# Second attention: the key's part of the decay exponent as ScalarE's bias

**Profiler page.** How to read it: one execution, slowest core, us unless ns; L and a number is a source line. 1 busy time by engine, 2 the same in 40 slices (tenths; PEclk the granted TensorE clock), 3 DMA queues, 4 the chain that set the end, 5 groups by cost and what they waited for, 6 DMA issues and landing times. The chain is left out here.

```text
span 703.8 us, 10764 instructions
## 1 busy us (share of the span) xinstructions
PE 550.6 (78%) x3879; PEld 436.7 (62%) x3879; DVE 464.5 (66%) x964; ACT 242.6 (34%) x430; POOL 317.3 (45%) x317
## 2 busy tenths in 40 slices
PE   3788899998986598776889999466589897578761
PEld 2666677787873476564668888344467676456540
DVE  4787775357353547978856988866657657446677
ACT  3355444222211555441213333222223332354330
POOL 6563311446549105544827864663316634401112
PEclk9999999999998589996889999658779997699995
DMA  9970000002101000000231440010001000000001
GB/s 162 301 168 19 24 2 1 23 23 68 46 1 45 1 1 1 1 3 22 53 75 46 114 120 22 24 45 0 1 0 46 1 0 1 0 1 2 1 3 60
DMA packets 9188, 26.87 MB, mean 38 GB/s; under 512 B 1968, under 2 KB 2736, under 8 KB 7856
## 3 DMA queue, kind: packets, MB, share of 16 engines
q1 hardware_dynamic: 9136, 26.19, 14.3%
HBM read 25.13 MB, written 1.05 MB: 37 GB/s over the span
## 5 line engine op out<-in xcount | busy, mean ns | idle before, releaser
L578 PE MATMUL ps<-arena,whi 128*128 128x512 f32 x464 | 166.6, 422 | 6.0 <-DVE tmpf L1810 4.0
L1401 POOL TENSOR_TENSOR arena<-tmpf,arena 128x512 fp32r<-128x512 f32 x58 | 76.9, 1327 | 152.7 <-ACT arena L960 152.7
L960 ACT ACTIVATE tmpf<-ps 128x512 f32<-128x512 f32 (+1 forms) x122 | 79.4, 651 | 148.3 <-PE ps L578 99.9
L578 PEld LDWEIGHTS ps<-arena,whi 128*128 128x128 f32 x464 | 93.6, 202 | 26.5 <-issue 4.4
L609 PE MATMUL ps<-whi,arena 128*128 128x256 f32 x464 | 94.2, 301 | 13.1 <-POOL arena L1401 13.1
L578 PE MATMUL ps<-arena,wlo 128*128 128x512 f32 x232 | 95.6, 412 | 0.0
L609 PEld LDWEIGHTS ps<-whi,arena 128*128 128x128 f32 x464 | 77.9, 198 | 19.4 <-POOL arena L1401 17.0
L1286 POOL TENSOR_TENSOR rstd<-ve,half 128x2 f32<-128x2 f32 x32 | 22.9, 714 | 106.0 <-DVE ve L1537 99.7
L609 PE MATMUL ps<-wlo,arena 128*128 128x256 f32 x232 | 67.3, 290 | 0.0
L1810 DVE SCALAR_TENSOR_TENSOR tmpf<-tmpf,ps 128x512 f32<-128x512 f32 x42 | 28.8, 685 | 48.1 <-ACT tmpf L960 37.0
L1374 POOL TENSOR_TENSOR wlo<-raww,whi 128x768 fp32r<-128x768 f32 x29 | 57.9, 1996 | 2.4
(11 more groups left out here) (249 smaller groups left out, 1194.3 us busy)
## 6 DMA issues: line engine op xcount, KB each, us to landing
raww<-in_wff SPq DMA_DIRECT2D x29, 384.0 KB, 3.0
rawk<-in_k SPq DMA_DIRECT2D x32, 128.0 KB, 8.3
rawk<-in_k SPq DMA_DIRECT2D x16, 256.0 KB, 5.0
x<-in_x SPq DMA_DIRECT2D x4, 256.0 KB, 8.8
ctx<-in_ctx SPq DMA_DIRECT2D x1, 1024.0 KB, 12.0
ctxT<-in_ctxT SPq DMA_DIRECT2D x1, 1024.0 KB, 12.2
out<-x SPq DMA_DIRECT2D x4, 256.0 KB, 2.3
cb<-in_cb SPq DMA_DIRECT2D x1, 640.0 KB, 13.0
```

The source lines that it names most:

```text
L578: mm = pe.matmul(ps[:, bank, :], wt[:, w % WR, col + k * P:col + (k + 1) * P], xt[:, k, hh * HALF:(hh + 1) * HALF], start=n == 0, stop=n == 5)
L960: return nc.scalar.activation(out_, in_, func, **kw).then_inc(*tick)
L1401: nc.gpsimd.tensor_tensor(hlo[:, i % 3, :], tmpf[:, 2 + i % 2, :], hhi[:, i % 3, :].bitcast(F32), ALU.subtract).then_inc(*s.h_lo.tick(part ...
```

**Old kernel.**

| what | before |
|---|---|
| median time of three runs | 708.21 us |
| the profiled execution's own time | 705.69 us |
| its span | 703.8 us |
| TensorE (PE) busy | 550.6 us, 78% |
| VectorE (DVE) busy | 464.5 us, 66% |
| ScalarE (ACT) busy | 242.6 us, 34% |
| GpSimd (POOL) busy | 317.3 us, 45% |

**Task.**

```python
log_f = jax.nn.log_sigmoid(fg)                 # F: its running sum
log_f_cum = jnp.concatenate([zeros, jnp.cumsum(log_f, axis=2)], axis=2)
fg_mat = log_f_cum - jnp.transpose(log_f_cum, (0, 1, 3, 2))
log_fg = jnp.where(ltr, fg_mat[:, :, 1:, 1:], -jnp.inf)
log_D = log_fg + jnp.transpose(ig, (0, 1, 3, 2))
max_log_D = jnp.max(log_D, axis=-1, keepdims=True)
D = jnp.exp(log_D - max_log_D)
C = qk * D
normalizer = jnp.maximum(jnp.abs(C.sum(-1, keepdims=True)), jnp.exp(-max_log_D))
h = jnp.einsum('bhst,bhtd->bhsd', C / (normalizer + EPS), vh)
...
```

**Patch.**

`stA` is gone, and with it its copy on ScalarE, its operation on VectorE and two matmuls a pair. `a` is transposed once ahead of the pairs into a new tile `aT` (two transposes into bank 3 and a copy by ScalarE), so that a key lies on a partition. The one exponential of 128x512 a pair becomes four of 128x128, one for each tile of keys and head, with a column of `aT` as bias.

```diff
-        stacks = sb("stacks", [P, 2, C], F32R)
+        stacks = sb("stacks", [P, C], F32R)
+        aT = sb("aT", [P, TB, P])
...
-        stA, stG = stacks[:, 0, :], stacks[:, 1, :]
+        stG = stacks[:]
...
                 bank_read[2] = s.E_done.at()
+                free(3)
+                for kt in range(TB):
+                    mm = pe.transpose(ps[:, 3, kt * P:(kt + 1) * P], rows[:, 4, kt * P:(kt + 1) * P], ident)
+                mm.then_inc(*s.pe_aT.tick())
+                bank_read[3] = s.aT_done.at()
...
-                    for kt in range(TB):
-                        pe.matmul(whole[:, kt, :, :], stA[:, kt * P:(kt + 1) * P],
-                                  ohr[:, b * H + 2 * pair:b * H + 2 * pair + 2].unsqueeze(2).broadcast_to([P, 2, P]),
-                                  start=kt == 0, stop=False, skip_group_check=True)
                     for o in range(2):
                         c = b * H + 2 * pair + o
                         pe.matmul(whole[:, :, o, :], ohr[:, c:c + 1].broadcast_to([P, P]),
-                                  stG.rearrange("p (t q) -> p t q", t=2), start=False, stop=False,
+                                  stG.rearrange("p (t q) -> p t q", t=2), start=o == 0, stop=False,
                                   skip_group_check=True)
...
-                for bank in (3, 6, 7):
+                for bank in (6, 7):
                     free(bank)
...
-                act_op(stA, rows[:, 4, :], copy, s.a_step.tick("sa"), scale=role("m1"))
                 act_op(stG, rows[:, 5, :], copy, s.a_step.tick("sg"), scale=role("n1"))
                 act.wait_ge(*s.pe_E.at())
                 act_op(rows[:, 6:8, :].rearrange("p a s -> p (a s)"), ps[:, 2, :], exp, s.E_done.tick())
+                act.wait_ge(*s.pe_aT.at())
+                act_op(aT[:].rearrange("p t c -> p (t c)"), ps[:, 3, 0:S], copy, s.aT_done.tick())
+                act.wait_ge(*s.aT_done.at())
...
-                            act_op(tmpf[:, i % 5 + 1, :], ps[:, 2 + pair % 2, :], exp, s.p_done.tick(2, b, pair))
+                            for n in range(4):
+                                kt, c = n // 2, 32 * b + 2 * pair + n % 2
+                                ins = nc.scalar.activation(tmpf[:, i % 5 + 1, n * P:(n + 1) * P],
+                                                           ps[:, 2 + pair % 2, n * P:(n + 1) * P], exp,
+                                                           bias=aT[:, kt, c:c + 1])
+                            ins.then_inc(*s.p_done.tick(2, b, pair))
...
-                link(V.scalar_tensor_tensor(stA, a, role("m2"), stA.bitcast(F32), AL.mult, AL.add))
```

More of the change, by code:

```diff
@@ L259, in flamingo @@
             pe_tw twT_done pe_g pe_u pe_bc bc_sb th_done a1_done h_done u_done h_hi h_lo pe_down pe_gate gate_done
-            pe_E E_done nat_copied ks_done pe_kv kv_done pe_hoff nat_done c_done var_done prep tgd zeroed
+            pe_E pe_aT aT_done E_done nat_copied ks_done pe_kv kv_done pe_hoff nat_done c_done var_done prep tgd zeroed
             biased q3_st x_hi x_lo reps_done pe_s3 r3_done pe_r3 v3_done wq_done pe_wmax wmx pe_wbc pe_wT wT pe_qT qT q_done q_pool""".split()
```

**Estimate beforehand.** It took TensorE to bound batch 0 and VectorE the later batches, with ScalarE about half idle. Terms: -0.4 ahead, -2.1 batch 0, +3.4 exposed pairs, +0.4 tail = +1.3 us, giving 709.5 us, range 704.0 to 717.0.

**After the run.** Change in run time: +0.75%.

| what | before | after |
|---|---|---|
| median time | 710.86 us (16 runs, 706.34 to 713.82) | 715.86 us (16 runs, 711.81 to 720.60) |
| ratio to before | 1 | 1.0075, 95% interval 1.0049 to 1.0101 |
| the profiled execution's time / span | 705.69 / 703.8 us | 715.81 / 713.8 us |
| ScalarE busy over the span | 242.6 us | 258.5 us |

The kernel became slower by 5.3 us (0.0075 x 710.86; 3.5 to 7.2 by the interval), within 1% of before. The two profiled executions are 10 us apart, so the traces show the mechanism and not the exact size; a second trace of each kernel was taken for that reason.

The account below looks back on a forecast made before the run.

Parts of the forecast that it names:

- a pair's exponentials take 0.65 us longer: Second attention, ScalarE: one exponential of 0.597 us becomes four of 0.31 us each, about 1.25 us, 0.65 us more.
- most of it is hidden behind VectorE's work of the batch before: Later 24 pairs: VectorE is mostly behind with the previous batch's normalisation, waiting for ScalarE only 6.4 us over 23 pairs.
- about 3.4 us shows in the later 24 pairs: Pairs after batch 0: 8 exposed pairs, each product 0.43 us later, lose 3.4 us.
- a third of the pairs is exposed: Later 24 pairs: a third taken as exposed to the later product, 8 x 0.43 = 3.4 us lost.
- VectorE is the limit in these batches: Batches after batch 0: VectorE limits at 16.20 of 18 us busy, with TensorE at 14.01.
- in batch 0 TensorE is the limit: Batch 0: TensorE 16.72 of 18 us busy at clock 0.84, so its saving counts: 8 x 0.26 = 2.1 us gained.
- about 0.4 us is won ahead of the pairs: Ahead of the loop: a ScalarE copy and VectorE operation leave, two transposes and a copy come; 0.4 us won or nothing.
- the tail adds 0.4 us: After the last pair of the second attention: the later product adds 0.4 us.
- The strongest way to the other side: ScalarE's in-order queue: 21 us more work delays query and output copies, about 720 us; slower by over 1% given 0.21.
- exposure at the product: Each pair's product in the second attention: 0.43 us later where nothing hides it; 32 pairs bound the loss at about 14 us.

**Why the prediction missed its sum.**

The second attention runs 32 pairs of heads in four batches of eight, 0 to 3. "The multiply" is VectorE's product of a pair's scores with its exponential, and a boundary is the time from a batch's last multiply to the first of the next.

The main cause of the loss is that the product of each pair waits for four exponentials (1.14 us) where it waited for one (0.60 us). It is shown: with one exponential a pair and the matmuls still gone (the key's part of the exponent left out), the kernel took 706.44 us, ratio 0.9932, against 715.86 us, 1.0075, after the change. With that one exponential and two spare ScalarE copies behind it, so that ScalarE was as busy as after the change (258.4 against 258.5 us of the span), it took 707.14 us, ratio 0.9948. So the lateness of the result costs, and the load on ScalarE does not measurably. Nor does the granted clock explain it: with four exponentials and the two matmuls put back, the mean over 12 runs was 0.891, the same as with the spare copies, and the kernel took 715.38 us, ratio 1.0062, some 8 us more. What ScalarE gave out late, TensorE and VectorE couldn't make good, though both were idle at times: the multiply waits for the exponential, and the score bank of two pairs later waits for the multiply.

The prediction was 709.5 us, a sum of +1.3 us on 708.21 us, with a range of 704.0 to 717.0; the time was 715.86 us and the loss by the ratio 5.3 us. The range held the time and the path was the right one, but the sum was a quarter of the loss. Of the 6.4 us between forecast and time, 2.7 us are the kernel before itself, whose median of 16 runs was 710.86 us and not the 708.21 us of the first three. The rest is the change. Step by step:

- That a pair's exponentials take 0.65 us longer: they take 0.54 us longer (0.60 to 1.14 us). The price came from ScalarE operations of 128x128 that read SBUF and start 0.29 us apart; these read PSUM and start 0.26 us apart. The page "ScalarE: Activation LUTs" of the Trainium skill, in the section "What ACT_TABLE_LOAD costs", has an activation with a per-partition bias at 280 ns + 0.833 ns a column, and 93 ns less without the pointer. It would give 387 ns for 128 columns and 613 ns for the old 512; the traces show 368 and 597, so they agree within 5%. By the page's figures, an estimate, most of a 128-column operation is the fixed part; the traces fit, as operations of half the columns started 0.20 us apart and not 0.13. How much of the 0.54 us is the cut and how much the operand per partition was not measured apart.
- That most of it is hidden behind VectorE's work of the batch before, and that about 3.4 us shows in the later 24 pairs: from the first multiply of batch 1 to the last of batch 3 the traces show 52.4 and 53.7 us before, 57.9 and 55.1 after. The means differ by 3.5 us. The size held, but two traces of the same kernel are up to 2.8 us apart, and that a third of the pairs is exposed was a guess that no trace confirms, so luck has a part in it. Within a batch, from first multiply to last, the means show 1.0 us more in batch 1, 0.3 in batch 2 and 1.0 in batch 3, and the two boundaries 1.2 together. At clock 1.00 a boundary took 0.6 us more with four exponentials than with one (5.7 against 5.1 us). That VectorE is the limit in these batches was read from one stretch, busy 16.20 of 18 us; in the stretches beside it it was 14.38 and 13.82.
- **The step that failed: that in batch 0 TensorE is the limit, so that the late exponential fits the gaps and two saved matmuls a pair win 2.1 us.** From the first multiply of batch 0 to the first of batch 1 it was 22.7 us in both traces before, and 22.3 and 22.4 after: 0.4 us won. TensorE was busy 16.42 of 18 us there after the change and 16.72 before, though with 131 matmuls against 145; its granted clock in the stretch was 0.78 and not 0.84. It also waited longer for VectorE's copy of the fourth group of queries (the two lines below). And the late exponential takes back what the matmuls give: with one exponential and the matmuls gone the same stretch took 21.7 us, and with the spare copies behind it 20.6 (one trace each), 1.0 and 2.1 us less than before. With four exponentials and the matmuls put back it took 22.3 us, no more than without them.
- That about 0.4 us is won ahead of the pairs: from VectorE's operation that starts the exponents of the gates to the first multiply it was 5.6 us before and 5.4 after, 0.2 us, although the first product then already waits for four exponentials. With one exponential it is 4.8 us.
- That the tail adds 0.4 us: from the last multiply to VectorE's next addition to x it was 12.7 us in both traces before and 13.1 in both after. But with the matmuls put back it was 12.1 us and with one exponential 12.9, so this 0.4 us can't be laid to the exponentials.
- The strongest way to the other side was ScalarE's in-order queue, up to 720 us. The test with spare copies speaks against that mechanism. The time came from the other one that the prediction had, exposure at the product.

The waits of TensorE's score matmuls for the query copy (line waited for, us, times, longest), before and after, 238 to 264 us:

```profile
PE ps L671 <- DVE arena L1558: 2.1, 1, 2.1
```

```profile
PE ps L677 <- DVE arena L1567: 2.7, 1, 2.7
```

A busy share of 16.7 in 18 us was read as "TensorE is the limit". But in the same stretch of the kernel before, 246 to 264 us, VectorE waited 9.3 us for ScalarE's result:

```profile
L1962 DVE SCALAR_TENSOR_TENSOR tmpf<-ps,tmpf 128x512 f32<-128x512 f32 x7 | 4.8, 692 | 9.3 <-ACT tmpf L960 9.3
```

So the round trip through the three engines has to be asked for as well as TensorE's share. On that round trip the change adds 0.54 us and takes 0.22. That this sets the pace of batch 0 is a reading that fits the stretches above; no trace follows it pair by pair.

Three things stay open. The pairs and what lies directly ahead of them account for 3.1 - 0.2 = 2.9 us of the loss in the means of two traces each; the runs give 3.5 to 7.2 us. The same traces are, in the means, 1.5 us apart already ahead of the pairs and 2.3 us apart behind them, in code that the change doesn't touch, and the traces of the experiments scatter there by as much. How much of that belongs to the change was not settled. Nor was the part of the clock: its mean over the runs fell from 0.898 before to 0.885 after the change and to 0.870 with eight exponentials, while it was 0.896 with one, so the late exponential may cost in part by way of it. And removing the two matmuls (with the copy and the operation that made their operand) is worth 0.0068 x 711 = 4.8 us beside one exponential, but the two matmuls nothing measurable beside four (ratio 1.0062 with them put back, 1.0075 without). At a boundary at clock 1.00 they were worth the same 0.2 us in both cases (5.3 against 5.1, 5.9 against 5.7), so the difference arises elsewhere; it was not taken apart further.

**What to carry to other kernels.**

Here work that moved from a busy engine to an idle one was paid by the time its result came, not by the load: ask which engine waits for this result in every round, and sum the change over the whole round trip (here + 0.54 - 0.22 us a pair). An operation that is cut so that each piece can have its own per-partition operand pays its fixed part per piece; on ScalarE 512 columns took 0.60 us in one and 1.14 us in four with a bias per partition. Before "this engine is the limit" is read from a busy share, look whether the others wait in the same stretch for the same chain.

**What the runs showed of the hardware.**

- ScalarE's exponential from PSUM with a bias per partition took 368 ns for 128 columns; for 64 the shortest took 306 ns and the mean of those run back to back was 359. New ones started 0.26 us and (1.75 - 0.36) / 7 = 0.20 us apart. The 512-column one without a bias operand took 597 ns.
- TensorE's granted clock in a batch boundary, where it does some 50 matmuls in 5 to 7 us and waits in between for small copies, was at its upper level (2.4 GHz, 1.00) in six of the ten such boundaries that are shown and mixed with the lower one (1.2 GHz; 0.74 to 0.80 in the mean) in the rest, and once each for the same boundary of the same program (1.00 and 0.74, 5.3 and 6.6 us). The mixed ones were 0.5 to 1.3 us longer than those at 1.00 of the same kernel.
